# Thirteen of the 32 low parts of A's columns made by accumulating transfers instead of by VectorE

## The diff under test

The 13 pieces with odd index from 7 to 31 (BY_DMA) lose VectorE's subtraction. For each, ScalarE writes the high part ATH[1] as before, then copies the raw piece from AT to a new contiguous tile RAW, then writes minus the high part to ATL[1]. GpSimd waits for that and issues a transfer that adds RAW onto ATL[1]; TensorE waits for the transfer's semaphore low_in. ScalarE overwrites RAW only after the transfer before has landed. Pieces 0 to 6 and the even ones keep VectorE. The scratch space for GpSimd's transfer descriptors grows from 1024 to 2048 bytes.

```diff
+        RAW = at("RAW", [HALF], F32, late_z_at + 4 * ROW)
...
+        neg_done = sem("neg_done")
+        low_in = sem("low_in")
...
+        BY_DMA = [i for i in range(7, 2 * NB, 2)]
...
# GpSimd, after all its other work
+            for n in range(len(BY_DMA)):
+                pool.wait_ge(neg_done, n + 1)
+                pool.dma_start(ATL[1][:, :], RAW[:, :], accum_op=ALU.add).then_inc(low_in, 16)
...
# ScalarE, column_high(i)
                 ins.then_inc(ath_done, 1)
+                if i in BY_DMA:
+                    if i > BY_DMA[0]:
+                        act.wait_ge(low_in, 16 * BY_DMA.index(i))
+                    for src, n, natural in half_pieces(m, h):
+                        nc.scalar.activation(half_place(RAW, n, natural), src, ACT.Copy)
+                    act.wait_ge(ath_done, i + 1)
+                    nc.scalar.activation(ATL[1][:, :], ATH[1][:, :].bitcast(F32), ACT.Copy, scale=-1.0
+                                         ).then_inc(neg_done, 1)
...
# VectorE, column_low(i)
                 m, h = HALVES[i]
+                if i in BY_DMA:
+                    return
...
# TensorE, second stage
-                pe.wait_ge(atl_done, i + 1)
+                if i in BY_DMA:
+                    pe.wait_ge(low_in, 16 * (BY_DMA.index(i) + 1))
+                else:
+                    pe.wait_ge(atl_done, i + 1 - sum(j < i for j in BY_DMA))
...
-    nc = bacc.Bacc("TRN2", target_bir_lowering=False, num_devices=1, dynamic_dma_scratch_size=1024)
+    nc = bacc.Bacc("TRN2", target_bir_lowering=False, num_devices=1, dynamic_dma_scratch_size=2048)
```

## The program it belongs to

```python
def adjacent_mat(adj):
    adj = adj + eye
    deg = sum(adj, axis=1)
    dinv = deg ** (-0.5)
    return dinv[:, None] * adj * dinv[None, :]

S = adjacent_mat((A + A.T) * 0.5)      # A = adj, 2048 x 2048, float32
y = A @ S                              # the reference's Coefficient2 is adj too
y = y @ x                              # x is 2048 x 512
out = layernorm(x + y)
```

## Baseline

| what | value |
|---|---|
| time of the two runs | 389.96 and 391.87 us (no separate time is recorded for the profiled execution) |
| span of the profiled execution | 394.5 us |
| TensorE matmul (PE) busy | 371.9 us, 94% |
| VectorE (DVE) busy | 240.9 us, 61% |
| ScalarE (ACT) busy | 118.4 us, 30% |
| GpSimd (POOL) busy | 31.6 us, 8% |
| chain of work that ended last | PE 75%, DMA 10%, DVE 7%, SyncE's queue 4%, ACT 2% |
| share of that chain on the second stage's three matmul lines | 15% each |
| mean granted TensorE clock | 0.987 |

### Its profile

How to read it: one execution, slowest core, us unless ns; L and a number is a source line. 1 busy time by engine, 2 the same in 40 slices (tenths; PEclk the granted TensorE clock), 3 DMA queues, 4 the chain that set the end, 5 groups by cost and what they waited for, 6 DMA issues and landing times.

```text
span 394.5 us, 4403 instructions
## 1 busy us (share of the span) xinstructions
PE 371.9 (94%) x1664; PEld 305.0 (77%) x1664; DVE 240.9 (61%) x469; ACT 118.4 (30%) x212; POOL 31.6 (8%) x59
## 2 busy tenths in 40 slices
PE   6979999799999999698999999999999999999993
PEld 6867887587888778586888888888888888888882
DVE  1588837767687993756749915735454444555554
ACT  3546701236223312232156521222212222112210
POOL 1000001420065200152000000000000000000000
PEclk9999999899999999899999999999999999999998
DMA  7999999999999939860011000310011111111102
GB/s 216 337 345 230 204 206 228 211 202 204 231 228 203 209 52 218 181 160 1 2 27 53 1 2 1 108 53 27 28 53 53 55 53 54 55 53 53 51 28 83
DMA packets 43220, 46.94 MB, mean 119 GB/s; under 512 B 1600, under 2 KB 34368, under 8 KB 41280
## 3 DMA queue, kind: packets, MB, share of 16 engines
q1 hardware_dynamic: 43200, 46.67, 51.3%
HBM read 42.47 MB, written 4.19 MB: 118 GB/s over the span
## 4 chain that ended last, share of the span: by engine, by line
PE 75%; DMA 10%; DVE 7%; SPq 4%; ACT 2%; issue 1%; DVEq 0%; ACTq 0%
PE bank L962 15%; PE bank L961 15%; PE bank L960 15%; PE bank L912 10%; PE bank L906 9%; PE bank L909 9%; DMA strip<-in_adj 5%; SPq L265 3%; DMA AT<-in_adj 3%; DMA col<-in_adj 3%; DVE strip L560 2%; DVE AT L557 1%; PE bank L879 1%; DVE SL L616 1%; ACT SH L394 1%
## 5 line engine op out<-in xcount | busy, mean ns | idle before, releaser
L960 PE MATMUL bank<-UH,ATH 128*128 128x512 f32 x256 | 99.6, 389 | 0.0
L961 PE MATMUL bank<-UL,ATH 128*128 128x512 f32 x256 | 99.6, 389 | 0.0
L962 PE MATMUL bank<-UH,ATL 128*128 128x512 f32 x256 | 99.6, 389 | 0.0
L912 PE MATMUL bank<-ZH,SL 128*128 128x512 f32 x232 | 92.2, 397 | 5.7 <-DVE SL L616 5.7
L909 PE MATMUL bank<-ZL,SH 128*128 128x512 f32 x232 | 92.0, 396 | 2.8 <-DVE ZL L622 2.8
L906 PE MATMUL bank<-ZH,SH 128*128 128x512 f32 x232 | 91.8, 396 | 0.6 <-DVE part L634 0.6
L794 DVE TENSOR_TENSOR ATL<-AT,ATH 128x512 fp32r<-128x512 f32 x64 | 41.4, 688 | 72.1 <-ACT ATH L429 72.1
L429 ACT ACTIVATE ATH<-AT 128x512 fp32r<-128x512 f32 x64 | 36.9, 623 | 84.5 <-PE bank L962 80.7
L912 PEld LDWEIGHTS bank<-ZH,SL 128*128 128x128 f32 x232 | 44.4, 191 | 17.2 <-DVE SL L616 8.1
L560 DVE SCALAR_TENSOR_TENSOR strip<-strip,AT 128x2048 f32<-128x2048 f32 (+1 forms) x19 | 37.1, 1955 | 32.0 <-DMA strip<-in_adj 24.2
L960 PEld LDWEIGHTS bank<-UH,ATH 128*128 128x128 f32 x256 | 48.1, 188 | 10.0
(11 more groups left out here) (53 smaller groups left out, 210.6 us busy)
## 6 DMA issues: line engine op xcount, KB each, us to landing
strip<-in_adj SPq DMA_DIRECT2D x15, 1024.0 KB, 12.2
AT<-in_adj SPq DMA_DIRECT2D x24, 512.0 KB, 10.3
XZ<-in_x SPq DMA_DIRECT2D x18, 256.0 KB, 8.5
xr<-in_x SPq DMA_DIRECT2D x16, 256.0 KB, 2.7
out<-outr SPq DMA_DIRECT2D x16, 256.0 KB, 2.0
col<-in_adj SPq DMA_DIRECT2D x3, 1024.0 KB, 10.0
col<-in_adj SPq DMA_DIRECT2D x4, 256.0 KB, 5.3
strip<-in_adj SPq DMA_DIRECT2D x4, 256.0 KB, 5.9
```

The costliest lines, as they stand in the source:

```text
L912: nc.tensor.matmul(banks[b][:, :], wl, ZH[zs][:, :], start=False, stop=stop).then_inc(prod_done, 1)
L960: nc.tensor.matmul(bank[:, :], wh, UH[:, k, :], start=opens and n == 0, stop=False)
L961: nc.tensor.matmul(bank[:, :], wh, UL[:, k, :], start=False, stop=False)
L962: last = nc.tensor.matmul(bank[:, :], wl, UH[:, k, :], start=False, stop=ends)
```

## On the chip

New time over old: 1.127, so slower.

| | before | after |
|---|---|---|
| median of 2 runs | 390.91 us | 441.46 us (439.48 and 443.44) |
| ratio of after to before | | 1.127, 95% interval 1.119 to 1.135 |
| profiled execution: time, span | (not recorded), 394.5 us | 439.48 us, 437.7 us |
| matmul busy (PE) | 371.9 us, 94% | 383.4 us, 88% |
| VectorE busy | 240.9 us | 223.5 us |

The account below looks back on a forecast made before the run. The prediction took TensorE to bound the second stage. To the 391 us of before it added about 50 us of waits at 13 odd pieces and 3 us for the clock, predicting 444 us, range 418 to 476.

Parts of the forecast that it names:

- TensorE bounds the second stage, and a piece has 5.44 us to be made unseen: Second stage: TensorE is always busy, pieces follow every 5.44 us, and two buffers leave that time for high and low part.
- The work taken off VectorE brings nothing: VectorE, 13 odd pieces: the 1.29 us taken off each was under the matmuls, so removing it gains nothing.
- 3.8 us ahead of the transfer's issue: Chain of an odd piece: high part 1.15 us, raw copy 1.15, negation about 1.1, semaphore hops some 0.4, in series.
- A transfer of 5.5 us: End of the odd piece's chain: the 512 KB adding transfer, with double read and software-made descriptors, estimated at 5.5 us.
- 3.9 us of waiting per odd piece, 50 us in all: TensorE at the 13 odd pieces: a chain of 9.3 us against 5.44 makes it wait 3.9 us each, about 50 us.
- 3 us for the clock, up to 20: Matmuls after stalls of about 4 us may start at the lower clock: 3 us in all, up to 20 if long low.
- The rival: Transfer lands within 1.6 us of the negation, chain fits in 5.44 us, kernel stays at 391 us; within 2%: chance 0.04.

## Looking back

### Why the prediction was right

The main cause: each of the 13 low parts made by transfer is ready 8.0 us after its buffer comes free, where TensorE has other work for 5.44 us only, so it waits 2.7 us 13 times (35.2 us in the trace, 39 us with the 0.3 us that each stop and restart costs besides), and around some of the waits the clock falls to its lower level for a stretch (8 us more). Bringing the chain to about 4.9 us, with all 13 transfers kept but each cut to one eighth of the bytes and the raw copy made before the buffer is free, gave 391.65 us against 392.23 before; doing the addition on VectorE with ScalarE's extra passes kept gave 393.43 against 392.5.

The forecast was 444 us (418 to 476); 441.46 was measured. Its steps:

- **TensorE bounds the second stage, and a piece has 5.44 us to be made unseen.** Held. The losses of the runs begin at that threshold: with a chain of 5.8 us the waits were 0.5 us, with one of about 4.9 us there were none but one of 0.3 us. No even piece was waited for, as forecast.
- **The work taken off VectorE brings nothing.** Held. VectorE's busy time fell by 17 us in the changed kernel, which is slower. In the kernel with the short chain it was 223.8 us busy, as in the changed one, and the time was that of before.
- **3.8 us ahead of the transfer's issue.** Nearly: 3.43 us. The raw copy took 1.05 us and the negation 0.96, where 1.15 and 1.1 were reckoned, and the hand-overs 0.28 where it was 0.4.
- **A transfer of 5.5 us, between 2.7 us for a plain one of half the size and 10.3 us for one of this size in the crowded first stage.** Too large: it lands in 4.6 us. In runs that changed the transfer alone, a plain one of the same size landed in 2.9 us, and an adding one of 64 KB in 2.4 us. So the addition, which the forecast counted as a double read, costs 1.7 us of the landing, and the DMA engines were busy for 36 us with the adding transfers and for 17 with the plain ones; that it is the second read that takes this time, no run shows. The rest is mostly a part that does not go with the bytes: taking the engines' share from each landing leaves 1.6 to 1.8 us in all three kinds (an estimate from their busy shares). The Trainium skill, page "DMA: Bandwidth & Descriptors", section "Anatomy of one DMA — SWDGE (gpsimd) path", fits a transfer issued by GpSimd by about 2.0 us and its bytes over 436 GB/s, which makes an estimate of 3.2 us for 512 KB. The plain transfer of this case, 2.9 us, agrees roughly; the adding one took 4.6, and for it the measurement decides.
- **3.9 us of waiting per odd piece, 50 us in all.** This was the mis-sized sum that follows from the two terms above: 2.7 us, with the stop and restart 3.0, or 39 us in all.
- **3 us for the clock, up to 20, since each stall may start the next matmuls at the lower level.** That the waits bring the clock down was right, the size was too small, 8 us, and the picture held only in part. The clock fell around 5 of the 13 waits. At 2 of the 5 it was down when the matmuls began again, as forecast; at the other 3 they began at 1.00 and it fell 1.0 to 1.5 us later. The lower level lasted for three to four microseconds of work each time, and such a pair of pieces took about 1.6 us longer. With ten extra matmuls in each wait, which leave about 0.4 us of standing still, the clock stayed at 1.00 and the time fell from 441.46 to 429.92 us.

That the total came so close was in part luck: two errors, 11 us too much for waiting and 5 us too little for the clock, partly cancel. The few microseconds left lie within the spread of the runs. The rival, a transfer landing within 1.6 us of the negation, did not come: even a transfer of one eighth took 2.4 us. With the raw copy moved away as well, such a transfer did fit, and what the rival forecast for a chain that fits, the time of before, was measured.

### What to carry to other kernels

Work moved off an engine that is not the bottleneck gained nothing here, and the new route must fit the time that the buffers allow: count it from the moment the buffer comes free to the moment the consumer would start, as a chain of latencies, not as busy time. Here a VectorE step of 1.3 us under the matmuls became a route with 4.6 us of transfer in it and cost 50 us. If such a route is wanted all the same, first take out of the chain what does not need the free buffer: moving one copy ahead of the wait gave back 17.5 us of the 50.

### What the runs showed of the hardware

- An adding SBUF to SBUF transfer of 512 KB from GpSimd's queue landed in 4.6 us, a plain one in 2.9 us, and an adding one of 64 KB in 2.4 us. The adding one occupied the DMA engines twice as long for the same packets (36 against 17 us summed over 13), and its issue took 0.86 us instead of 0.53. Landing less engine time was 1.6 to 1.8 us for all three (an estimate).
- Around waits of 2.6 to 3.0 us, with TensorE busy between them, the granted clock fell to 0.50 at five waits in a row and at none of the other eight: the pairs behind those five took 15.3 to 15.6 us, the others 13.8 to 13.9. It fell up to half a microsecond before the restart at two of them and 1.0 to 1.5 us behind it at three. With waits of 1.7 to 2.3 us it fell behind 2 of 12, and the longest wait was not one of them. Why it fell at some and not at others was not tested.
- 130 matmuls whose results are thrown away made the kernel 11.5 us faster than without them. The clock stayed at 1.00 with them, and that accounts for about 8 us; the two profiled executions are 8.9 us apart.
